# One task list for all blocks of a softmax pipeline, instead of a restart per block

**Profiler page.** One profiled execution on the slowest core, in us unless ns is written; L12 is line 12 of the kernel. 1 busy time (PEld: TensorE's weight loads), 2 busy tenths in 40 slices (PEclk: granted clock), 3 DMA queues, 4 the chain that ended last, 5 costly groups with the idle time before them and its releaser, 6 DMA issues.

```text
span 4136.6 us, 55933 instructions; the slowest of 8 cores (4097.9 to 4136.6 us)
## 1 busy us (share of the span) xinstructions
PE 2516.3 (61%) x18326; PEld 1204.0 (29%) x18326; DVE 1447.4 (35%) x3373; ACT 1468.1 (35%) x1602; POOL 333.1 (8%) x258
## 2 busy tenths in 40 slices
PE   3287547546666657387732774566467666564876
PEld 0144202213333322244201442122234343212441
DVE  4121056633444435221241310566334444341212
ACT  1007413314656531027210174233046565310372
POOL 0000005630000000000000000056200000000000
PEclk8575557868888778675565855587778787886755
DMA  4410330032111130400235003300330111304003
GB/s 117 92 21 2 57 92 28 36 81 50 42 28 36 27 67 31 92 1 1 92 127 96 17 2 67 82 34 36 84 62 22 42 22 26 67 39 84 1 2 107
DMA packets 355659, 207.79 MB, mean 50 GB/s; under 512 B 292630, under 2 KB 301078, under 8 KB 355378
## 3 DMA queue, kind: packets, MB, share of 16 engines
q1 hardware_dynamic: 215570, 109.55, 9.8%
q0 software_dynamic: 26144, 44.31, 6.5%
q10 hardware_dynamic: 113664, 50.34, 4.9%
HBM read 114.20 MB, written 79.76 MB: 47 GB/s over the span
## 4 chain that ended last, share of the span: by engine, by line
PE 39%; DVE 19%; ACT 17%; DMA 9%; issue 9%; ACTq 4%; SPq 1%; DVEq 1%; POOL 0%; POOLq 0%
ACT big_b L978 7%; ACT big_b L608 7%; PE pw L1003 5%; ACTq L202 4%; PE pw L628 4%; PE pw L539 3%; PE pw L690 3%; PE pw L957 3%; PE pw L810 3%; PE pw L1094 3%; PE pw L596 3%; PE pw L493 3%; PE pw L366 2%; PE pw L364 2%; DVE zstrip L1063 2%
## 5 line engine op out<-in xcount | busy, mean ns | idle before, releaser
L978 ACT ACTIVATE big_b<-pw,c 128x1024 bf16<-128x1024 f32 x576 | 641.7, 1114 | 534.1 <-PE pw L966 458.8
L608 ACT ACTIVATE big_b<-pw 128x1024 bf16<-128x1024 f32 x512 | 524.3, 1024 | 673.1 <-PE pw L596 648.7
L1003 PE MATMUL pw<-vstrips,big_b 128*128 128x129 bf16 x4352 | 392.5, 239 | 351.6 <-DVE stats L1050 127.1
L1003 PEld LDWEIGHTS pw<-vstrips,big_b 128*128 128x128 bf16 x4352 | 299.5, 107 | 484.1 <-issue 484.1
L787 PE MATMUL pw<-big_b,reg_a 128*128 128x512 bf16 x1024 | 283.5, 445 | 233.7 <-ACT scr L867 132.2
L628 PE MATMUL pw<-vstrips,big_b 128*128 128x65 bf16 x4096 | 306.9, 240 | 155.2 <-ACT big_b L608 99.4
L628 PEld LDWEIGHTS pw<-vstrips,big_b 128*128 128x128 bf16 x4096 | 236.7, 125 | 357.9 <-issue 357.9
L957 PE MATMUL pw<-qk_strm 64*128 64x256 bf16 x2304 | 313.8, 304 | 31.5 <-DMA vstrips<-vhat_d 31.4
L596 PE MATMUL pw<-qk_strm 64*128 64x256 bf16 x2048 | 296.8, 402 | 3.0 <-DVE vstrips L573 3.0
L329 ACT ACTIVATE scr<-x_res 128x1024 f32<-128x1024 f32 x96 | 101.5, 1057 | 400.4 <-DVE stats L327 321.8
L651 DVE RECIPROCAL stats<-pw 128x2 f32<-128x2 f32 x128 | 21.9, 171 | 609.1 <-PE pw L628 592.4
(11 more groups left out here) (174 smaller groups left out, 2786.7 us busy)
## 6 DMA issues: line engine op xcount, KB each, us to landing
x_res<-x SPq DMA_DIRECT2D x32, 512.0 KB
y<-x_res SPq DMA_DIRECT2D x32, 512.0 KB
lnx_d<-pt ACTq DMA_DIRECT2D x48, 256.0 KB, 2.1
vstrips<-vhat_d SPq DMA_DIRECT2D x16, 516.0 KB
big_b<-ffn_wkT POOLq DMA_DIRECT2D x4, 2048.0 KB, 23.0
big_b<-ffn_wvT POOLq DMA_DIRECT2D x4, 2048.0 KB, 18.6
zhat_d<-zstrip SPq DMA_DIRECT2D x16, 512.0 KB
lnx_d<-qk_bf ACTq DMA_DIRECT2D x24, 256.0 KB, 2.0
```

The lines of the kernel that those rows point to most:

```text
L608: P.act(lambda e, pw=pw, g=g: e.activation(out=self.big_b[:, (g % 4) * 1024:(g % 4) * 1024 + 1024], in_=pw[:, 0:1024], func=AF.Exp, scale= ...
L978: P.act(lambda e, pw=pw, gi=gi: e.activation(out=self.big_b[:, (gi % 4) * 1024:(gi % 4) * 1024 + 1024], in_=pw[:, 0:1024], func=AF.Exp, sc ...
L1003: vst=vst, first=first, last=last: e.matmul(ob[:, qi * 129:(qi + 1) * 129], self.big_b[:, (gi % 4) * 1024 + hi * 512 + ki * 256 + qi * 128 ...
```

**Old kernel.**

| | before |
|---|---|
| time, median of 2 runs | 4151.62 us (4139.00 to 4164.24) |
| profiled execution, own time | 4138.22 us |
| its span, slowest core (core 6) | 4136.6 us |
| spans of the 8 cores | 4097.9 to 4136.6 us |
| TensorE busy / ScalarE busy / VectorE busy | 2516.3 / 1468.1 / 1447.4 us |
| exponentials of `emit_ffn_attn` (line 608) | 512, mean 1024 ns, 524.3 us |
| its score matmuls (line 596) and value matmuls (line 628) | 2048 and 4096 |

**Reference program.**

```python
x = x + 0.5 * ffn(layernorm(x))
x = x + attn(layernorm(x))          # causal, 8 heads, differential
x = x + 0.5 * ffn(layernorm(x))

def ffn(x):                         # per sequence, S = 2048, dh = 64, K = 4 heads
    ...                             # routing; Qk, Kk, Vk of the chosen heads
    scores = einsum('bksd,bktd->bkst', Qk, Kk) / sqrt(dh)
    attn = softmax(scores, axis=-1)
    out = einsum('bkst,bktd->bksd', attn, Vk)
    return out.transpose(0, 2, 1, 3).reshape(B, S, K * dh) @ Wo + bo
```

**Patch.** The three emitters of a step now take an index into one list of 2 x 8 x 8 = 128 tasks, and one loop runs over the list. The scores of task i+2 and the exponential of task i+1 are emitted around the value product of task i also where a block ends. The PSUM tile is chosen by i % 2, the slot of `big_b` by i % 4; since a block has 8 tasks, these are the tiles and slots of before. The matmuls, exponentials and divisions are the same in number and shape.

```diff
+        tasks = [(hp, qh, g) for hp in range(2) for qh in range(8) for g in range(8)]
+        bst = {}
         for hp in range(2):
             for qh in range(8):
                 o = qh % 2
-                obs = (self.pb[2 * o], self.pb[2 * o + 1])
-                oput = [0, 0]
...
+                bst[(hp, qh)] = {"obs": (self.pb[2 * o], self.pb[2 * o + 1]),
+                                 "oput": [0, 0]}
...
-                sc_ms = {0: emit_scores(0), 1: emit_scores(1)}
-                e_ms = {0: emit_exp(0, sc_ms[0])}
-                pe_av = 0
-                for g in range(8):
-                    if g + 1 < 8:
-                        e_ms[g + 1] = emit_exp(g + 1, sc_ms[g + 1])
-                    pe_av = emit_av(g, e_ms[g])
-                    if g + 2 < 8:
-                        sc_ms[g + 2] = emit_scores(g + 2)
-                P.wait("dve", self.PE, pe_av)
...
+        M = len(tasks)
+        sc_ms = {0: emit_scores(0), 1: emit_scores(1)}
+        e_ms = {0: emit_exp(0, sc_ms[0])}
+        for i in range(M):
+            if i + 1 < M:
+                e_ms[i + 1] = emit_exp(i + 1, sc_ms[i + 1])
+            pe_av = emit_av(i, e_ms[i])
+            if i + 2 < M:
+                sc_ms[i + 2] = emit_scores(i + 2)
+            hp, qh, g = tasks[i]
+            if g != 7:
+                continue
+            o = qh % 2
+            obs = bst[(hp, qh)]["obs"]
+            P.wait("dve", self.PE, pe_av)
...
```

More of the change, by code:

```diff
@@ L637, in emit_ffn_attn @@
-                sc_ms = {0: emit_scores(0), 1: emit_scores(1)}
-                e_ms = {0: emit_exp(0, sc_ms[0])}
-                pe_av = 0
-                for g in range(8):
-                    if g + 1 < 8:
-                        e_ms[g + 1] = emit_exp(g + 1, sc_ms[g + 1])
-                    pe_av = emit_av(g, e_ms[g])
-                    if g + 2 < 8:
-                        sc_ms[g + 2] = emit_scores(g + 2)
-                P.wait("dve", self.PE, pe_av)
-                for hi in range(2):
[L648 to L652, removed]
-                    for qi in range(2):
[L654 to L657, removed]
@@ L658, in emit_ffn_attn, with emit_scores @@
-                fixup_ms[o] = self.DVE.n
+                bst[(hp, qh)] = {"obs": (self.pb[2 * o], self.pb[2 * o + 1]),
+                                 "oput": [0, 0]}
+        n_mm_out = 2 * 16
+        def emit_scores(i):
+            hp, qh, g = tasks[i]
+            pw = self.pbig[i % 2]
+            P.wait("pe", self.ACT, exp_ms[i % 2])
+            for ki, kt in enumerate((2 * g, 2 * g + 1)):
+                for hi in range(2):
+                    P.pe(lambda e, hp=hp, qh=qh, kt=kt, ki=ki, hi=hi, pw=pw: e.matmul(
+                        pw[:, hi * 512 + ki * 256:hi * 512 + (ki + 1) * 256],
+                        self.ksel[hi * 64:(hi + 1) * 64, hp * S + kt * 128:hp * S + (kt + 1) * 128],
+                        self.qsel[hi * 64:(hi + 1) * 64, hp * S + qh * 256:hp * S + (qh + 1) * 256],
+                        start=(ki == 0), stop=(ki == 1),
+                        tile_position=(hi * 64, 0)), inc=(ki == 1 and hi == 1))
+            return self.PE.n
@@ new lines, in emit_exp, with emit_av @@
+        def emit_exp(i, pe_ms):
+            pw = self.pbig[i % 2]
+            P.wait("act", self.PE, pe_ms)
+            P.wait("act", self.PE, av_ms.get(i % 4, 0))
+            P.act(lambda e, pw=pw, i=i: e.activation(
+                out=self.big_b[:, (i % 4) * 1024:(i % 4) * 1024 + 1024],
+                in_=pw[:, 0:1024], func=AF.Exp, scale=0.125))
+            exp_ms[i % 2] = self.ACT.n
+            return self.ACT.n
+        def emit_av(i, act_ms):
+            hp, qh, g = tasks[i]
+            sb = bst[(hp, qh)]
+            obs, oput = sb["obs"], sb["oput"]
+            P.wait("pe", self.ACT, act_ms)
+            if oput[0] == 0:
+                P.wait("pe", self.DVE, fixup_ms[qh % 2])
+            for hi in range(2):
+                ob = obs[hi]
+                h = 2 * hp + hi
+                for ki in range(2):
+                    kt = 2 * g + ki
+                    for qi in range(2):
+                        first = (oput[hi] == 0)
+                        oput[hi] += 1
+                        last = (oput[hi] == n_mm_out)
+                        P.pe(lambda e, h=h, hi=hi, i=i, ki=ki, kt=kt, qi=qi, ob=ob,
+                             first=first, last=last: e.matmul(
+                            ob[:, qi * 65:(qi + 1) * 65],
+                            self.big_b[:, (i % 4) * 1024 + hi * 512 + ki * 256 + qi * 128:
+                                       (i % 4) * 1024 + hi * 512 + ki * 256 + (qi + 1) * 128],
+                            self.vstrips[:, h * 1040 + kt * 65: h * 1040 + (kt + 1) * 65],
+                            start=first, stop=last), inc=last)
+            av_ms[i % 4] = self.PE.n
+            return self.PE.n
@@ new lines, in emit_ffn_attn @@
+        M = len(tasks)
[7 more added lines that the diff above has]
+                sc_ms[i + 2] = emit_scores(i + 2)
+            hp, qh, g = tasks[i]
+            if g != 7:
[3 more added lines that the diff above has]
+            P.wait("dve", self.PE, pe_av)
+            for hi in range(2):
+                h = 2 * hp + hi
+                ob = obs[hi]
+                dn = self.stats[:, 160 + 2 * hi:162 + 2 * hi]
+                P.dve(lambda e, ob=ob, dn=dn: e.reciprocal(
+                    dn, ob[:, 0:130].rearrange("p (a c) -> p a c", c=65)[:, :, 64:65]))
+                for qi in range(2):
+                    qt = 2 * qh + qi
+                    P.dve(lambda e, ob=ob, dn=dn, qi=qi, qt=qt, h=h: e.tensor_scalar(
+                        self.zstrip[:, qt * 256 + h * 64: qt * 256 + (h + 1) * 64],
+                        ob[:, qi * 65: qi * 65 + 64], dn[:, qi:qi + 1], None, ALU.mult))
+            fixup_ms[o] = self.DVE.n
```

**Predicted.** The prediction took a loop through TensorE and ScalarE, neither full, to set the time; 60 block boundaries at 1.22 us save 73 us, from 4151.62 us to about 4078 us. It predicted 4076 us, range 4040 to 4100 us.

**After the run.** Change in run time: -1.7%.

| | before | after |
|---|---|---|
| time, median | 4149.35 us (10 runs, 4139.00 to 4186.66) | 4084.31 us (11 runs, 4061.71 to 4118.30) |
| ratio to before, 95% interval | | 0.9825 (0.9792 to 0.9858) |
| profiled execution, own time | 4138.22 us | 4083.95 us |
| its span, slowest core | 4136.6 us (core 6) | 4082.4 us (core 5) |
| spans of the 8 cores | 4097.9 to 4136.6 us | 4020.2 to 4082.4 us |

By the ratio the kernel became 1.75% faster, about 73 us, with an interval of 59 to 86 us; the medians differ by 65 us. One of the 11 runs of the kernel after, 4118.30 us, was in a slower state of the chip and does not count in the ratio; the others end at 4100.75 us. The interval reaches past 2%, so whether the gain is more or less than 2% stays open. The time lies 8 us above the predicted 4076 us, inside the range of 4040 to 4100 us.

What follows compares the result with a forecast made beforehand.

Steps and rivals of the forecast that it cites:

- the restart of the pipeline at each block: At a block's start: ScalarE's wait of 1.49 us lies on the path and is removed, 1.22 us less per block boundary.
- beside the path: VectorE's division, 1.48 us busy in a block, was claimed not to set the time, because the banks alternate.
- 73 us forecast: Gain over the four stages: 15 inner block boundaries each, 60 x 1.22 = 73 us.
- four pairs, 4 x 2.52 = 10.08 us: Time of a block left without the restart, against 11.30 us before: four pairs of steps at 2.52 us each.
- The loop sets the time, not an engine: Where the change acts, neither TensorE nor ScalarE is full; a loop through both gives 2.52 us per pair of steps.
- The other rhythm: Every exponential, not every second, waits 0.49 us: 12.1 us a block, 50 us more in all, about 4200 us; slower: 0.03.
- The clock: In the stage, filled gaps bring 2.4 GHz: exponentials every 1.07 us, 8.56 us a block, another 97 us, about 3980 us; 1 in 8.

**Why the prediction was right, and one term too large.**

**Main cause: the restart of the pipeline at each block.** The prediction said that the next block's first scores stood behind the last value product, which waits for the last exponential, and that ScalarE therefore waited 1.49 us at each block's start. That is shown, and it is why the kernel became faster: with the scores emitted ahead across the block's end this wait fell to 0.38 us, and a block takes 10.18 us instead of 11.30. With only these two score groups put back behind the value product, in the new list, the kernel took 4155.81 us, 0.9986 of the kernel before (0.9947 to 1.0025), and the stages (the four stretches of `emit_ffn_attn`, each from its first to its last exponential) 177.8 to 178.9 us instead of 161.1. With the restart moved to the middle of the block the wait of 1.50 us moved with it, and the stages took 178.8 to 179.9 us; the division at the block's end stayed beside the path, as forecast. The four stages together became 68.3 us shorter in the profiled executions; the medians of the kernel differ by 65 us.

**The sum: 73 us forecast, 68.3 us measured in the stages.** The term that was mis-sized is "four pairs, 4 x 2.52 = 10.08 us" for a block without the restart. The timeline has 10.18 us, and the missing 0.1 us could be read before: the second pair of a block waited 0.49 us and not 0.38. That the ratio of the runs also comes to about 73 us bears nothing out, since its interval is 59 to 86 us. TensorE takes up two waits ahead of a block's first value product, for the exponential and then for the division of two blocks back, which ended long ago. The second is satisfied, but it is taken up only once the first has come, and that costs time in the loop. With the two waits swapped, the wait of 0.49 us is gone: pairs of 2.52 us follow one another through a block, 10.08 us, and the stages took 159.6 to 161.0 us instead of 160.8 to 161.3, 159.6 to 159.9 us in the last two. The Trainium skill, page "Perfetto Trace Analysis", section "Identifying Dependency Chains", notes that an instruction that waits for several engines may have extra semaphore instructions put in front of it. The rows here show no such instruction; what they show is that the order of the two waits costs 0.11 us.

**The loop sets the time, not an engine.** The prediction put it so: two score tiles, and a loop through ScalarE and TensorE for each. The rows of the kernel after in the next paragraph give its sum: exponential 1.02, 0.15 to the value product, 0.53 until the scores start, 0.61 for them, 0.21 to the next exponential in the same score tile: 2.52 us for two tiles, 1.26 us a step. TensorE was busy 142 of 161 us in the stage, which looks nearly full. But with the scores of the step after next emitted ahead of the value product, a step took 1.12 us at the same clock of 0.50 and the kernel 4009.26 us, 0.9619 of the kernel before. The clock rose to 1.00 in that kernel, but the step does not come from it: 32 exponentials took 35.62 us with the clock at 1.00 and 35.62 us with a fall to 0.50 among them. The Trainium skill, "Perfetto Trace Analysis", section "Optimization Strategy", says that a gap that repeats on the engine that should be saturated can mean too little SBUF or PSUM for the next tile. The gap of 0.38 us did belong to two score tiles in turn, but no more PSUM was needed: another order closed it.

**The other rhythm came, and cost nothing.** The prediction's way to the other side was a rhythm in which every exponential waits, at 12.1 us a block. In parts of the stage exponentials do run singly. From the timeline of the kernel after, core 5, TensorE and ScalarE:

```profile
341.15 1.02 ACT L611 ACTIVATE big_b<-pw 128x1024 bf16<-128x1024 f32 x1 [0.37 <-ACT big_b L611]
...
342.32 0.60 PE L634 MATMUL pw<-vstrips,big_b 128*128 128x65 bf16 x8
342.38 1.02 ACT L611 ACTIVATE big_b<-pw 128x1024 bf16<-128x1024 f32 x1 [0.21 <-PE pw L599]
...
342.85 0.61 PE L599 MATMUL pw<-qk_strm 64*128 64x256 bf16 x4
...
343.67 1.02 ACT L611 ACTIVATE big_b<-pw 128x1024 bf16<-128x1024 f32 x1 [0.26 <-PE pw L599]
```

From 341.15 to 343.67 are again 2.52 us, split as 1.23 and 1.29, and the block with these rows takes 10.19 us (339.75 to 349.94), as one of pairs does. Each score tile goes round its own loop in 2.52 us, however the two tiles lie to each other. The price of 12.1 us gave every step a wait of 0.49 us; in the rows of single exponentials that follow one another the waits are 0.21 and 0.26 us, 0.47 for two steps together.

**The clock did not come.** The forecast gave 1 in 8 to TensorE's clock rising to 2.4 GHz with the denser work, and about 3980 us then. The stage started at 1.00 and fell to 0.50 (1.2 GHz) some 3 us in, and stayed there for the rest. Busy times and granted clock of the kernel after on core 5:

```profile
300.00:302.00 2.00, 0.94 (x19) 0.66 (x20) 0.00 (x0) 1.82 (x3) 0.00 (x0) 1.00 0.01 4
302.00:304.00 2.00, 1.76 (x23) 0.79 (x20) 0.00 (x0) 1.79 (x2) 0.00 (x0) 0.56 0.00 0
304.00:306.00 2.00, 1.74 (x24) 1.10 (x24) 0.00 (x0) 1.65 (x2) 0.00 (x0) 0.50 0.04 8
```

In the kernel before, on core 6, it fell in the same way:

```profile
302.00:304.00 2.00, 1.61 (x22) 1.06 (x20) 0.00 (x0) 1.58 (x3) 0.00 (x0) 0.53 0.00 0
```

The reason that the forecast gave, that TensorE's work still stands between waits, is argued and not shown. TensorE did still pause in the kernel after, 1.74 of 2.00 us busy. But in the kernel with the scores ahead of the value product the clock came up and then stayed at 1.00 with a pause of 0.37 us in every step, so such pauses did not bring it down there.

The price of this rival was too high as well. It took 1.07 us from one exponential to the next, half of the 2.14 us of a pair, which leaves out a gap of 0.09 us. The first four exponentials of this stage, still at the high clock, took 4.37 us, so they start (4.37 - 1.02) / 3 = 1.12 us apart. That makes 8.93 us a block instead of 8.56, some 74 us instead of 97, and about 4004 us, an estimate from these rows. What a clock of 2.4 GHz through the whole stage would give in this order was not tried.

**What to carry to other kernels.**

When an in-order engine runs a software pipeline, look at the seam between two blocks: a prologue that is emitted behind the last dependent step of the block before costs the whole round trip each time, here 1.1 us x 60, and one list of tasks over all blocks removes it. Inside the pipeline add up the loop of one buffer, with the latencies between engines; if that sum divided by the number of buffers is the measured step, an engine's busy share of 88% is no limit, and moving the work that does not release the buffer behind the work that does shortens the step. Of several waits in front of a critical instruction, put the one that is long satisfied first.

**What was not expected of the hardware.**

With the scores of the step after next emitted ahead of the value product, the granted clock fell to 0.50 early in the first stage, as in the other kernels. But after some 6 us in which TensorE ran without a gap it rose to 1.00 and stayed there for the rest of that stage (core 7), although TensorE was then busy only 67.92 of 101 us and paused 0.37 us in nearly every step. In the second stage on core 0 it fell to 0.50 three times and was back at 1.00 within 8 us each time, again behind a stretch in which TensorE was busy nearly without a gap (4.00, 3.89 and 4.00 of 4 us). In the kernel after, TensorE was busier in the same slice, at the low clock and with pauses, and the clock did not rise in the stage:

```profile
340.00:441.00 101.00, 89.72 (x955) 47.20 (x952) 14.78 (x60) 81.38 (x80) 0.00 (x0) 0.50 0.01 2
```

With the scores ahead the step was 1.12 us at either clock, since ScalarE set it, so the clock was worth nothing in these stages.

An already satisfied wait in front of a matmul, taken up behind the wait that matters, cost 0.11 us: the wait at the second pair of a block was 0.49 us instead of 0.38, and the 0.49 went away when the two waits were swapped.
